# Queries and values of four chunks as seven block products instead of eight, keys and scores beside them

### What is the reference?

```python
xn = layernorm(x)                                  # x: 4 positions x 4096 x 1024, f32
q, k, v = split(xn @ Wqkv.T + bqkv)                # 3 x 1024 outputs, 16 heads of 64
scores = mask + scale * einsum('bnd,bmd->bnm', q, k)   # 4 positions by 4, within a column
# the mask blocks key positions ahead of a row group of four: with 4 positions it blocks none
s = einsum('bnm,bmd->bnd', softmax(scores), v) @ Wproj.T + bproj
logits = xn @ sel_w.T + sel_b                      # 1024 outputs x 8 components
comp = einsum('bsi,noi->bsno', xn, comp_w) + comp_b
g = silu(comp at the argmax of logits over the 8)  # one component per output and token
out = x + s * g
```

### What does the change do?

In chunks 3 to 6 the queries' piece and the values' piece (each 128 outputs by 1,024 inputs) and the tokens (halves of the inputs by halves of the tokens) are put together as 2 by 2 blocks, and the seven products of the rounds' scheme, of eight matmuls each, replace the eight units of queries and values. Their sums use three f32 buffers (`stage`, and a third place in `qk`), so the first loads that used `stage` (`copy_base`) wait for these chunks, behind the first eight `spread`s. Two of the three chunk places of `qk` remain. Keys have one PSUM bank of the slot that the scores leave free. The four score groups of chunk 2 run later, those of chunks 3 to 6 between the products of the next chunk, and the last four behind all of chunk 7. VectorE's list takes over the additions and combinations; ten `weigh_values` stand ahead of the rounds, three of them in chunk 6 and seven in chunk 7, and 22 in the rounds. At the end the residual has five buffers in place of three, and the last of the 16 units is projected, finished and stored in two halves. `combine`, the `snap_` functions, `add_c11`, `add_c12` and `add_c22` count products from 0 to 35 now and take their operands from the new places.

```diff
-NQKV = 90
+NQKV = 58
+NPAIR = 4
...
-    if oc > 4:
-        return []
...
-FIRST_FFN_UNIT = 12
+    first = FIRST_FFN_UNIT + oc * 4 + (2 if p == 3 else 0)
+    return [first, first + 1] if p in (0, 3) and first < 32 else []
+FIRST_FFN_UNIT = 10
...
+def pair_pieces(g):
+    return (3 * g + 9, 3 * g + 11) if g < NPAIR else (24 + 2 * (g - NPAIR), 25 + 2 * (g - NPAIR))
...
+    def residual(u):
+        return abuf[:, u % 5, :].bitcast(F32) if u % 5 < 2 else stage[:, u % 5 - 2, :]
     def load_residual(e, u):
-        if u < 3:
+        if u < 2:
+            e.wait_ge(p2_ok, 32)
+        elif u < 5:
             e.wait_ge(diff_ok, 56)
         else:
-            e.wait_ge(out_ok, u - 2)
-        e.dma_start(out=stage[:, u % 3, :],
-                    in_=xf_h[u // 2, :, (u % 2) * 1024:(u % 2) * 1024 + 1024]).then_inc(xr_in[u % 3], 16)
+            e.wait_ge(out_ok, u - 4)
+        e.dma_start(out=residual(u),
+                    in_=xf_h[u // 2, :, (u % 2) * 1024:(u % 2) * 1024 + 1024]).then_inc(xr_in[u % 5], 16)
...
     def store_unit(e, u):
-        e.wait_ge(out_ok, u + 1)
-        e.dma_start(out=out_h[u // 2, :, (u % 2) * 1024:(u % 2) * 1024 + 1024],
-                    in_=outs[:, u % 4, :]).then_inc(o_done[u % 4], 16)
+        for q in range(2 if u == 15 else 1):
+            part = slice(q * 512, q * 512 + 512) if u == 15 else slice(0, 1024)
+            tok = (u % 2) * 1024
+            e.wait_ge(out_ok, u + 1 + q)
+            e.dma_start(out=out_h[u // 2, :, tok + part.start:tok + part.stop],
+                        in_=outs[:, u % 4, part]).then_inc(o_done[u % 4], 16)
...
         load_base(e, 0)
+        store_weights(e, 0)
+        for j in range(8):
+            spread(e, j)
+        e.wait_ge(c12_ok, NPAIR)
+        e.wait_ge(c22_ok, NPAIR)
         copy_base(e, 0)
         copy_base(e, 1)
-        store_weights(e, 0)
-        for j in range(FIRST_FFN_UNIT + 2):
+        for j in range(8, FIRST_FFN_UNIT + 2):
...
+            if u == 41:
+                e.wait_ge(dif_ok, 1)
+            if 35 < u < 47:
+                e.wait_ge(qkv_out, u)
+            elif u in (47, 48):
+                e.wait_ge(c21_ok, NPAIR)
+            elif u in (49, 50):
+                e.wait_ge(c11_ok, NPAIR)
+            elif u in (51, 52):
+                e.wait_ge(c12_ok, NPAIR)
+            elif u >= 6 and u != 35:
...
+        def paired_chunk(c):
+            g = c - 3
+            if g:
+                e.wait_ge(c11_ok, g)
+            else:
+                e.wait_ge(qkv_out, 35)
+                e.wait_ge(tx_ok, 4)
+            product_2(g)
+            product_1(g)
+            weight_wait(e, c * 3 + 1)
+            qkv_matmuls(c, 1, 1)
+            product_6(g)
+            score_matmuls(4 * c - 4)
+            if g:
+                e.wait_ge(c12_ok, g)
+            product_5(g)
+            qkv_matmuls(c, 1, 2)
+            score_matmuls(4 * c - 3)
+            product_7(g)
+            product_3(g)
+            score_matmuls(4 * c - 2)
+            qkv_matmuls(c, 1, 3)
+            score_matmuls(4 * c - 1)
+            product_4(g)
...
+            if paired(c):
+                paired_chunk(c)
+                continue
             for comp in range(3):
                 weight_wait(e, c * 3 + comp)
                 for tb in range(4):
                     if (comp, tb) != (1, 0):
                         qkv_matmuls(c, comp, tb)
                     at = comp * 4 + tb
-                    if c == 2 and 1 <= at <= 8:
-                        score_matmuls(at - 1)
-                    elif c > 2 and at == 0:
-                        score_matmuls(4 * c - 1)
-                    if at >= 9:
-                        score_matmuls(4 * c + at - 9)
-        score_matmuls(31)
+                    if c == 2 and at >= 4:
+                        score_matmuls(at - 4)
+                    elif c == 7 and at < 8 and at % 2:
+                        score_matmuls(24 + at // 2)
+        for j in range(28, 32):
+            score_matmuls(j)
...
+            if paired(c):
+                g = c - 3
+                key_bias(c)
+                snap_s1(g)
+                if c == 5:
+                    exponential(0)
+                qkv_evict(c, 1, 1)
+                snap_u2(g)
+                snap_s5(g)
+                qkv_evict(c, 1, 2)
+                snap_u3(g)
+                qkv_evict(c, 1, 3)
+                evict_c21(g)
+                continue
...
+        combine(0)
+        for j in range(8, 12):
             products(j)
-        softmax_head(0)
-        softmax_tail(0)
-        for j in range(16, 20):
-            products(j)
-        for c in range(5, NC):
-            for j in range(4 * (c - 5), 4 * (c - 5) + 4):
-                weigh_values(j, 0)
-            if c == 7:
-                combine(0)
+        for c in range(3, 7):
+            g = c - 3
+            add_c11(g)
+            if c < 6:
+                combine(g + 1)
+            if c == 5:
+                softmax_tail(0)
+            if c == 6:
+                for j in range(3):
+                    weigh_values(j, 0)
+            add_c22(g)
+            add_c12(g)
+            if c == 4:
+                softmax_head(0)
             for j in range(4 * c, 4 * c + 4):
                 products(j)
+        for j in range(3, FIRST_FFN_UNIT):
+            weigh_values(j, 0)
+        combine(NPAIR)
+        for j in range(28, 32):
+            products(j)
         softmax_head(1)
...
         def products(j):
...
+            if paired(c):
+                e.wait_ge((c11_ok, c12_ok)[n // 2], c - 2)
             if j >= 2:
                 e.wait_ge(sc_pe, j - 1)
...
         def epilogue(u):
...
+            for q in range(2 if u == 15 else 1):
+                part = slice(q * 512, q * 512 + 512) if u == 15 else slice(0, 1024)
+                e.wait_ge(proj_pe, u + 1 + q)
...
```

More of the change, by code:

```diff
@@ L40, in qkv_unit, with paired, qk_home @@
         return tb * 6 + c * 3 + comp
-    return 24 + (c - 2) * 11 + (tb, 3 + tb, 7 + tb)[comp]
+    if 3 <= c < 7:
+        return 35 + (c - 3) * 3 + tb - 1
+    return (24 if c == 2 else 47) + (tb, 3 + tb, 7 + tb)[comp]
+def paired(c):
+    return 3 <= c < 7
+def qk_home(c):
+    return c if c < 3 else (c - 3) % 2
+def pair_pieces(g):
+    return (3 * g + 9, 3 * g + 11) if g < NPAIR else (24 + 2 * (g - NPAIR), 25 + 2 * (g - NPAIR))
 def sel_step(oc, n, h):
@@ L218, in build_program @@
     silu_ok = sem("silu_ok")
-    xr_in = [sem(f"xr_in{i}") for i in range(3)]
+    xr_in = [sem(f"xr_in{i}") for i in range(5)]
     proj_pe = sem("proj_pe")
@@ L242, in weight_wait, with piece_used @@
             e.wait_ge(w_in[home(i)], 16 * 4)
+    def piece_used(e, i):
+        if paired(i // 3) and i % 3 != 1:
+            e.wait_ge(p4_pe, i // 3 - 2)
+        else:
+            e.wait_ge(qkv_pe, qkv_unit(i // 3, i % 3, 3) + 1)
     def difference(d):
@@ L328, in sync_program @@
             load_residual(e, u)
[L329 to L332, removed]
+            if u >= 4:
+                store_unit(e, u - 4)
+        for u in range(12, 16):
+            store_unit(e, u)
         for i in range(4):
-            e.wait_ge(o_done[i], 64)
+            e.wait_ge(o_done[i], 80 if i == 3 else 64)
     def tensor_program(e):
@@ L402, in tensor_program, with product_1, product_2 @@
         X22 = xnT[:, KH:KC, 1024:2048]
+        def product_1(g):
+            a = pair_pieces(g)[0]
+            weight_wait(e, a)
+            if g:
+                e.wait_ge(c21_ok, g)
+            product(sA, weight(a)[:, 0:KH, :], X11, True, p1_pe)
+        def product_2(g):
+            a = pair_pieces(g)[0]
+            weight_wait(e, a)
+            product(sB, weight(a)[:, KH:KC, :], X21, True, p2_pe)
         def first_products(r):
             oc, p = r // 4, r % 4
-            a, b = 24 + 2 * r, 25 + 2 * r
-            weight_wait(e, a)
             if r == 0:
                 e.wait_ge(qkv_out, NQKV)
-            else:
-                e.wait_ge(c21_ok, r)
-            product(sA, weight(a)[:, 0:KH, :], X11, True, p1_pe)
+            product_1(NPAIR + r)
             if r:
@@ L420, in first_products, with product_6, product_5, free_c @@
                     select_read(oc, 2 * p - 2, 1)
[L421 to L428, removed]
+            product_2(NPAIR + r)
+        def product_6(g):
+            e.wait_ge(comb_ok, 4 * g + 4)
+            e.wait_ge(s1_ok, g + 1)
+            product(sA, comb[:, g % 2, 1], Tx[:, 1], False, p6_pe)
+        def product_5(g):
+            product(sC, comb[:, g % 2, 0], Tx[:, 0], True, p5_pe)
+        def free_c(r):
             oc, p = r // 4, r % 4
@@ L432, in product_5, with product_3, product_7, product_4 @@
             elif p == 1:
-                e.wait_ge(c12_ok, r)
+                e.wait_ge(c12_ok, NPAIR + r)
             elif p:
                 select_read(oc, 2 * p - 1, 1)
[L436 to L449, removed]
+        def product_3(g):
+            e.wait_ge(s5_ok, g + 1)
```

(121 more changed lines are left out.)

116 lines of the change are left out of this document (52 added, 64 removed).

### What did one profiled run look like?

The page is one execution under the profiler, slowest core; times in us unless marked ns, Lnnn a source line. Parts: engine busy times, 40 slices in busy tenths (PEclk is TensorE's granted clock), DMA queues, the critical chain, the costliest instruction groups (busy, mean ns, idle before and its releaser), DMA issues.

```text
span 1054.4 us, 14408 instructions; the slowest of 8 cores (1047.5 to 1054.4 us)
## 1 busy us (share of the span) xinstructions
PE 1009.4 (96%) x4721; PEld 456.6 (43%) x4816; DVE 764.1 (72%) x802; ACT 351.1 (33%) x389; POOL 104.2 (10%) x163
## 2 busy tenths in 40 slices
PE   3897998999999999999999999999999999999997
PEld 1442443444444444444444444444444444444443
DVE  5657257868778878777977788785776677577676
ACT  3642343443225323432342243234323422421200
POOL 2010000110110101111101101110111011100100
PEclk9999998999999999999999999999999999999999
DMA  9633255775547455744655484544444354532398
GB/s 244 178 41 81 32 104 128 170 177 121 122 101 183 118 115 116 163 102 100 136 126 122 100 183 119 115 100 101 100 100 100 82 121 103 115 69 53 58 305 275
DMA packets 44503, 131.30 MB, mean 125 GB/s; under 512 B 6416, under 2 KB 6544, under 8 KB 44432
## 3 DMA queue, kind: packets, MB, share of 16 engines
q0 software_dynamic: 21888, 54.54, 31.7%
q1 hardware_dynamic: 22544, 75.85, 22.2%
HBM read 117.52 MB, written 8.65 MB: 120 GB/s over the span
## 4 chain that ended last, share of the span: by engine, by line
PE 90%; DMA 4%; DVE 2%; issue 2%; ACT 0%; SPq 0%; POOL 0%; DVEq 0%; ACTq 0%; POOLq 0%
PE slot L378 37%; PE slot L396 37%; PE slot L357 11%; PE slot L505 5%; DMA ring<-w 2%; DMA abuf<-scr 1%; PE slot L367 1%; DMA xt<-x 1%; DMA scr<-Aw 0%; DVE prod L742 0%; DVE P2q L778 0%; PE slot L345 0%; POOL ring L970 0%; DVE T1q L782 0%; DVE Tx L724 0%
## 5 line engine op out<-in xcount | busy, mean ns | idle before, releaser
L378 PE MATMUL slot<-xnT,ring 128*128 128x512 bf16 x1759 | 402.3, 379 | 1.7
L378 PEld LDWEIGHTS slot<-xnT,ring 128*128 128x128 bf16 x1792 | 175.3, 98 | 211.4
L863 DVE SCALAR_TENSOR_TENSOR mask<-slot,bd,Mx 128x1024 uint16<-128x1024 f32 x96 | 123.0, 1281 | 113.5 <-PE slot L378 113.4
L396 PE MATMUL slot<-Tx,comb 128*128 128x512 bf16 x755 | 173.9, 379 | 0.7
L357 PE MATMUL slot<-xnT,ring 128*128 128x512 bf16 x559 | 135.7, 392 | 10.6 <-DVE xnT L711 8.5
L878 DVE COPY_PREDICATED Fg<-mask,Cb 128x1024 bf16<-128x1024 uint16 x112 | 134.0, 1221 | 4.5 <-DVE Cb L832 4.5
L396 PE MATMUL slot<-xnT,ring 128*128 128x512 bf16 x500 | 114.9, 379 | 1.0 <-ACT vA L563 0.4
L396 PEld LDWEIGHTS slot<-Tx,comb 128*128 128x128 bf16 x768 | 75.1, 98 | 90.6
L867 DVE SCALAR_TENSOR_TENSOR Mx<-slot,bd,Mx 128x1024 f32<-128x1024 f32 x80 | 102.7, 1283 | 8.7 <-DVE mask L863 0.5
L970 POOL DMA_DIRECT2D ring<-w x96 | 52.3, 553 | 571.3 <-PE slot L396 397.1
L357 PEld LDWEIGHTS slot<-xnT,ring 128*128 128x128 bf16 x576 | 54.7, 100 | 79.4 <-issue 23.8
(11 more groups left out here) (74 smaller groups left out, 739.6 us busy)
## 6 DMA issues: line engine op xcount, KB each, us to landing
stage<-stage SPq DMA_DIRECT2D x56, 512.0 KB, 3.4
stage<-ws POOLq DMA_DIRECT2D x56, 512.0 KB, 6.1
ring<-w POOLq DMA_DIRECT2D x96, 256.0 KB, 4.9
abuf<-scr SPq DMA_DIRECT2D x64, 256.0 KB, 4.6
xt<-x SPq DMA_DIRECT2D x16, 512.0 KB, 9.3
stage<-xf SPq DMA_DIRECT2D x16, 512.0 KB, 6.6
out<-Tx SPq DMA_DIRECT2D x16, 512.0 KB, 5.3
stage<-ws SPq DMA_DIRECT2D x8, 512.0 KB, 3.8
```

What stands on the lines that cost most here:

```text
L378: mm = e.matmul(ps[:, q * 512:(q + 1) * 512], difference(d)[:, k, :], xnT[:, k, tok:tok + 512], start=(k == 0), stop=(k == KC - 1))
L396: mm = e.matmul(ps[:, q * 512:(q + 1) * 512], stat[:, k, :], mov[:, k, q * 512:(q + 1) * 512], start=(first and k == 0), stop=(k == KH - 1 ...
L863: e.scalar_tensor_tensor(out=mask[:, h, :], in0=ps[:], scalar=bd[:, col:col + 1], in1=Mx[:, h, :], op0=ALU.add, op1=ALU.is_gt).then_inc(ma ...
```

### How long did it take before?

| | before |
|---|---|
| time, median of 3 | 1057.18 us (1054.17 to 1057.26) |
| profiled execution: its own time, its span | 1055.94 us, 1054.4 us on the slowest core |
| TensorE busy | 1009.4 us (96%) |
| VectorE, ScalarE, GpSimd busy | 764.1 (72%), 351.1 (33%), 104.2 us (10%) |
| granted TensorE clock, mean of a core | 0.993 to 0.998 |
| chain of waits: TensorE, DMA, VectorE, issue | 90%, 4%, 2%, 2% |
| VectorE, `products`, each of 32 | 1222 ns |
| VectorE, an addition over 128x1024 f32 as in `add_c11` | 1280 ns |
| ScalarE, a copy of 128x1024 f32 as in `snap_s5` | 1012 ns |
| VectorE, last instruction of the last epilogue: start and length | 1050.19 us, 1.22 us |

### Did it help?

New time over old: 1.024, so slower.

| | before | after |
|---|---|---|
| time, median of 8 executions each | 1055.98 us (1054.15 to 1057.59) | 1081.15 us (1080.29 to 1082.83) |
| ratio to before | | 1.024, 95% interval 1.0227 to 1.0252 |
| profiled execution: own time, span | 1055.94, 1054.4 us | 1080.91, 1079.3 us |
| start of the rounds | 219.67 us | 244.45 us |
| rounds (start to start of the projection) | 773.6 us | 774.6 us |

The kernel is slower by 25 us, and it is all there when the rounds begin: 244.45 less 219.67 is 24.8 us. The rounds take 1.1 us more, which is the slow matmuls at their start, and the end 1.0 us less.

The account below looks back on a forecast made before the run. TensorE was taken to bound the chunks, waiting wherever VectorE's list is late. To 1057.2 us came 16.7 for the later rounds and 2.6 for slow matmuls, less 1 at the end: 1075.5, predicted as 1075 us, range 1064 to 1086.

Parts of the forecast that it names:

- VectorE's list of ten weighings of the values before the rounds: From `add_c11` of chunk 6 to the rounds: 48 us of VectorE work, about 51 with waits, against TensorE's 31.
- The saving: Chunks 3 to 6: one product of eight matmuls less in each, 1.73 us apiece, 6.9 us in all.
- what ate it: Within each of four paired chunks: TensorE about 2 us idle before the third product, which eats the 6.9 us.
- The token sums: Ahead of chunk 3: TensorE about 6 us idle for four sums of 2.29 us each, much like before; no difference.
- The start of the rounds, 16.7 us later: End of chunk 7: rounds begin at 236.4 us instead of 219.67, with `add_c11` of chunk 6 done at 185.4.
- Slow matmuls at the start of the rounds: Behind an idle stretch of some 15 us before the rounds: slow matmuls, 2.6 us more.
- The halved last unit: At the kernel's end: the last unit done in halves gains about 1 us.
- The residual's new buffers: At the kernel's end: the residual was never waited for, so no gain was counted.

### Why was the prediction right, and which of its terms were too small?

**The direction and the main cause.** The prediction gave 1075 us, with 1064 to 1086 as its range; 1081.15 us were measured. It said that VectorE's list of ten weighings of the values before the rounds, with the last four of the score products behind them, would let the rounds begin late. That is the main cause. Up to chunk 7 the two kernels are level (197.77 us against 197.67). The rounds began at 244.45 us instead of 219.67, which is the whole difference. With the copies of the selector's base issued earlier, so that nothing else held TensorE, it had finished chunk 7 at 219.6 us and stood 20.1 us for VectorE's product. With two of the weighings moved into the rounds as well, all work done, the wait was 11.1 us and the kernel took 1074.2 us, 7 us less than the changed one. With seven weighings and their loads cut to 16 of 2,048 columns instead, beside the early copies, it took 1069.5 us, 11.6 us less. The page "PSUM — Partial Sum Buffer" of the Trainium skill, section "Engine vs sequencer instructions", says that VectorE's queue is strictly first in, first out; the traces agree, as products whose keys were ready (in the run with early copies they were evicted by 216.7 us) started only at 238.4 us. The weighings pile up there because they begin late: the first one ran at 188.8 us instead of 153.3, with the softmax weights of the first 16 score groups ready 29.6 us later and its place behind `add_c11` of chunk 6 in the list. The prediction took the list as it stood; no run tried another place for the weighings or an earlier softmax.

**The saving and what ate it.** One product less in each of four chunks was put at 6.9 us in all, and about 2 us idle in each of them against it, because the order score group, VectorE's last product, `add_c11`, ScalarE's copy stands ahead of the third block product. Measured: 2.01 us four times. With `add_c11` ahead of that last product and nothing else changed, all four waits were gone, a paired chunk took 19.0 us instead of 21.2, and the kernel 1072.2 us, 9 us less. A chunk of the kernel before lasts 20.7 us, so the seven products do save the expected 1.7 us a chunk, and the order of VectorE's list had taken it back.

**The token sums.** About 6 us of wait ahead of chunk 3 were predicted, as before; 6.47 us were measured (5.66 us before).

**The start of the rounds, 16.7 us later: too small.** It was 24.8 us. Two terms were missed. The first is the slow matmuls inside the paired chunks: only those behind the long waits were counted, but two of the four 2.01 us waits had them too. `add_c11` of chunk 6 ended at 188.9 us instead of 185.4, 3.5 us late. The longer matmuls behind the two waits, 3.31 and 2.94 us instead of 1.89, with their followers, add up to 3.2 us. The second is the loads of the weighings: from there to the start of the rounds the prediction counted 51 us, 3 of them for all waits on VectorE's list, and it took 55.5, as VectorE waited 8.1 us: 2.3 for a score group, and 5.8 (0.32, 0.92 and 4.53) for loads, in a stretch that also had the copies and additions of the selector's rows.

**What was not seen at all: ScalarE's hold.** The prediction put nothing on the copies of the selector's base, which stand behind the eighth load of softmax weights, `spread(7)`, on SyncE's queue. That load waits until the third of the seven weighings has read its buffer, so the copies were issued at 217.3 us, the first difference of the selector's weights reached ScalarE at 229.8 us, and the key evictions of chunk 7 stood behind it. TensorE waited 14.1 us for that, the largest single wait of the trace. It cost next to nothing: with the copies earlier that wait was gone, and the kernel took 1080.6 and 1081.3 us, against 1081.15. That the forecast did not suffer from the omission is luck, as a longer hold was there to cover it. It becomes a limit once VectorE's list is short: with the seven weighings cut to 16 columns and the copies late, TensorE waited 8.5 us for ScalarE and the kernel took 1074.0 us; with the copies earlier as well it took 1069.5 us.

**Behind the start of the rounds.** Slow matmuls at the start of the rounds were put at 2.6 us and cost 1.1 us (the first two products 4.68 us instead of 3.61). The halved last unit was put at 1 us and gave 1.0 us: from the start of the projection to the end of the span it is 60.2 us instead of 61.2. The residual's new buffers gave nothing that the trace shows, as none of its loads was waited for in either kernel.

With short weighings, early copies and the addition ahead together, the kernel took 1059.5 us, 0.29% above the kernel before, though most of seven weighings was left out. Its rounds begin at 219.89 us, level with the kernel before: the four products saved are eaten by waits ahead of them, 6.5 us for the token sums and 8.4 us for products, against 9.5 us for both together in the kernel before. What it is slower by lies in the first rounds, where the first two products take 5.79 us instead of 3.61 and two waits take 2.2 us. Whether a kernel with all its work and these orders mended would be faster than the one before was not tried.

### What carries over to other kernels?

When seven products take the place of eight, the additions for them go to the other engines. Write down each other engine's list for the stretch and add it up against TensorE's: here VectorE had some 48 us of work, 55.5 us with its waits, for a stretch in which TensorE had 31, and that gave most of the result. Within a list, put what the matmul engine waits for ahead of what it doesn't. And the longest wait in a trace is not yet the cause: look for a second engine that would have come just as late, and take one away to see. Here TensorE's longest wait in this stretch, 14.1 us, was worth 0.7 us at the start of the rounds.

### What did the runs show of the hardware?

A wait of 2.01 us can be followed by slow matmuls or not. Four such waits in the kernel after stand behind the same work in the same order; these are windows from the end of each wait (columns: window, length, PE busy, PEld busy, DVE busy, ACT busy, POOL busy, granted clock as a share of 2.4 GHz, DMA share, GB/s):

```profile
123.40:128.00 4.60, 4.57 (x16) 1.50 (x17) 2.86 (x3) 1.38 (x2) 0.00 (x0) 0.63 0.00 0
146.20:150.60 4.40, 4.35 (x25) 1.66 (x26) 2.90 (x3) 1.55 (x3) 0.00 (x0) 1.00 0.01 2
167.40:172.00 4.60, 4.57 (x16) 1.47 (x17) 4.36 (x6) 1.39 (x2) 0.00 (x0) 0.63 0.00 0
190.20:195.00 4.80, 4.80 (x27) 1.84 (x28) 4.42 (x5) 1.95 (x3) 0.00 (x0) 1.00 0.45 127
```

The mean granted clock was 0.63 behind the first and third wait, a mixture of the 1.2 and the 2.4 GHz level, and 1.00 behind the others. Which of the four are slow is not fixed by the work around them: with early copies and short weighings the first and the second were (3.36 and 2.31 us), with the same 2.01 us ahead of each. With the waits taken away by the earlier `add_c11`, the granted clock was 1.00 from 113.0 us to the end of chunk 6. The page "TensorE: Matmul & The Clock Gate" of the Trainium skill, section "What's actually happening", describes these two levels as the two states that one sees, set by how busy the engine has been recently. The traces agree as far as whole stretches at one level go: in the kernel before the granted clock was 0.50 from 101.60 to 106.60 us, behind a wait of 5.66 us, and 1.00 from 111 to 121 us.

A load was slow where transfers from another queue ran beside it. In the kernel after, one load of 256 KB issued by SyncE at 223.1 us beside two additions issued by GpSimd landed after 10.3 us, against a median of 4.8 us; with the copies and additions earlier, VectorE did not wait for that load, and another one took 10.1 us in the new place; cut to 16 columns, that one still kept VectorE waiting 5.41 us, as against 5.42. The page "DMA: Bandwidth & Descriptors" of the Trainium skill, section "Issuing engines are not separate DMA queues", says that transfers of all engines run on the same 16 DMA engines and interleave; these two loads agree.
